# A GNN kernel on one core: number rows and ranks in PSUM, a masked source written by the sort, and another order of VectorE's loop in layer 0

**Profile.** The page is one execution under the profiler, slowest core; times in us unless marked ns, Lnnn a source line. Parts: engine busy times, 40 slices in busy tenths (PEclk is TensorE's granted clock), DMA queues, the critical chain, the costliest instruction groups (busy, mean ns, idle before and its releaser), DMA issues. The chain is left out here.

```text
span 8732.5 us, 207241 instructions
## 1 busy us (share of the span) xinstructions
PE 5685.3 (65%) x47384; PEld 4826.7 (55%) x47385; DVE 5337.5 (61%) x18392; ACT 4008.4 (46%) x12701; POOL 6175.8 (71%) x6748
## 2 busy tenths in 40 slices
PE   1777777777567777777774544555444488877777
PEld 0666666666366666666663444444444366657666
DVE  6655555555678888888887222222222377778888
ACT  4222222222266666666663222222222255558887
POOL 0777777777367777777772677777777766668887
PEclk9555555555699999999997555555555588889999
DMA  4222222222153333333332222222222233338887
GB/s 158 81 80 80 80 80 80 80 80 80 50 191 101 101 101 101 101 100 100 100 101 31 72 79 79 80 79 79 80 79 80 78 72 72 73 73 206 205 204 194
DMA packets 896745, 860.16 MB, mean 99 GB/s; under 512 B 351030, under 2 KB 750453, under 8 KB 896695
## 3 DMA queue, kind: packets, MB, share of 16 engines
q1 hardware_dynamic: 690972, 444.79, 19.7%
q0 software_dynamic: 184384, 386.29, 14.3%
q10 hardware_dynamic: 21338, 28.51, 0.9%
HBM read 529.46 MB, written 329.66 MB: 98 GB/s over the span
## 5 line engine op out<-in xcount | busy, mean ns | idle before, releaser
L1069 POOL DMA_INDIRECT layer_bt<-table_b,layer_row x1660 | 1574.0, 948 | 756.8 <-issue 536.0
L641 POOL DMA_INDIRECT rows_by_source<-sort_edge,sort_row_i x1612 | 1606.6, 997 | 684.4 <-issue 487.7
L1390 POOL DMA_INDIRECT rows_by_target<-send_msg,send_want x1660 | 1593.9, 960 | 652.7 <-issue 504.8
L1454 PE MATMUL send_ps_x<-lut_x,send_hot_t 128*128 x4980 | 871.5, 365 | 1034.2 <-ACT send_msg L1415 1022.2
L1454 PEld LDWEIGHTS send_ps_x<-lut_x,send_hot_t 128*128 128x128 bf16 x4980 | 648.1, 130 | 1213.3 <-issue 1142.5
L1434 DVE COPY send_msg<-send_ps_x 128x384 f32<-128x384 f32 x415 | 231.3, 557 | 1554.0 <-DMA rows_by_target<-send_msg,send_want 1554.0
L1819 POOL TENSOR_SCALAR target_hot<-iota,target_dest,target_weight 128x128 f32<-128x128 f32 x902 | 770.4, 861 | 129.5 <-DVE target_weight L1907 120.4
L1240 PE MATMUL layer_ps_ag<-lut,layer_hot_t 128*128 x4980 | 839.1, 275 | 31.2 <-issue 28.8
L561 PE MATMUL sort_ps_attr<-ident,sort_raw 128*65 128x128 f32 x1612 | 412.6, 406 | 627.7 <-ACT sort_attr_t L607 593.1
L1407 ACT ACTIVATE send_hot_t<-send_ps_hot 128x512 bf16<-128x512 bf16 x415 | 247.8, 597 | 1192.0 <-PE send_ps_hot L991 1192.0
L1547 POOL TENSOR_SCALAR weights_hot<-iota,weights_row 128x128 bf16<-128x128 f32 x902 | 586.8, 664 | 287.4 <-DMA weights_row<-rows_by_target 282.0
(11 more groups left out here) (241 smaller groups left out, 14341.7 us busy)
## 6 DMA issues: line engine op xcount, KB each, us to landing
target_msg<-rows_by_target SPq DMA_DIRECT2D x451, 256.0 KB, 3.7
layer_row<-rows_by_source SPq DMA_DIRECT2D x415, 268.0 KB
weights_row<-rows_by_target SPq DMA_DIRECT2D x451, 136.0 KB, 2.6
target_line<-sources_by_target SPq DMA_DIRECT2D x451, 128.0 KB, 3.4
sort_raw<-edge_attr SPq DMA_DIRECT2D x402, 140.0 KB, 2.2
layer_bt<-table_b,layer_row POOLq DMA_INDIRECT x1660
rows_by_target<-send_msg,send_want POOLq DMA_INDIRECT x1660, 2.4
rows_by_source<-sort_edge,sort_row_i POOLq DMA_INDIRECT x1612
```

What stands on the lines that cost most here:

```text
L641: nc.gpsimd.indirect_dma_start(c.rows_s[:, :], bass.IndirectOffsetOnAxis(row_i[:, q, 0, j:j + 1], 0), edge[:, q, j, :], None).then_inc(edg ...
L1069: nc.gpsimd.indirect_dma_start(bt[:, q, j, :], None, c.tab_b[0:pl.n, :], bass.IndirectOffsetOnAxis(row_i[:, q, j, DST:DST + 1], 0)).then_i ...
L1390: nc.gpsimd.indirect_dma_start(c.rows_d[:, :], bass.IndirectOffsetOnAxis(want[:, q, j:j + 1], 0), msg[:, q, j, :], None).then_inc(sent[q], 16)
L1454: last = t_.matmul(ps_x[t][:, j, 0:W], hot_t[:, t, j * P:(j + 1) * P], c.lut_x[:, bass.ds(blocks[j // UNIT[0]] * (3 * W) + k * W, W)], sta ...
```

**Timings so far.**

| what | us |
|---|---|
| time, median of 3 | 8731.23 |
| the profiled execution: its own time | 8734.29 |
| the profiled execution: span | 8732.5 |
| GpSimd busy / VectorE busy / TensorE busy | 6175.8 / 5337.5 / 5685.3 |
| sort, groups of 4 tiles | 403 |
| layer 0, groups of 4 tiles | 415 |
| layer 0, ScalarE's tanh to the last scale of one group (3005.14 to 3007.50) | 2.36 |
| layer 0, TensorE's look-up of one group (3004.60 to 3007.05) | 2.45 |
| layer 0, TensorE's sums of one group, busy | 1.06 |

**Task.**

```python
h = relu(layernorm(x))
# layer 0, for every edge
ni, nj = h[src], h[dst]
mask = edge_attr[:, 0:1] < 8
f = elu(concat([ni, nj, ni - nj, edge_attr[:, :65]]) @ Wf + bf) * mask
a = tanh((ni @ Wq) * (f @ Wk) * scale @ Wa)
s = exp(a) / exp(segment_sum(a, src))[src]
x = x + (h + segment_sum(s * f, src)) @ Wu + bu
# layer 1
h = relu(layernorm(x))
w = sigmoid(gelu(concat([h[src], h[dst]]) @ w1 + b1) @ w2 + b2)
deg = segment_sum(concat([w, ones]), concat([dst, nodes]))
norm = deg[src] ** -0.5 * w * deg[dst] ** -0.5
x = x + segment_sum((h @ conv_w)[src] * norm, dst) + (h @ conv_w) / deg + conv_b
```

**Modification.** In the sort, the row of block numbers (`iota`) that both one-hots compare with is copied once to a bank of PSUM; the ranks are formed in place in the PSUM bank of the prefix sums, so that TensorE waits for the rank product (`rank_b`) before it writes the bank again. The column of the row that held the first attribute, written by ScalarE, now holds the source's number times the mask, written by VectorE. In layer 0 `sources`, which formed that product, is gone; the four one-hots become one operation that reads the numbers 1 to 128 from PSUM; and VectorE's loop has a new order, with the one-hots and the four adds of the sums first.

```diff
-FIRST_ATTR, SRC_1, SRC_HI, DST_LO, DST, DROW = 128, 129, 130, 131, 132, 133
+MASKED, SRC_1, SRC_HI, DST_LO, DST, DROW = 128, 129, 130, 131, 132, 133
 SW = 134
 T_META = 4
...
     pl = Plan(n_nodes, n_edges, d, attr, Wf.shape[0] - 3 * d, w1.shape[1])
     nb, hid, ef = pl.nb, pl.hid, pl.ef
-    assert d == P == FIRST_ATTR
+    assert d == P == MASKED
     c = Shared()
...
         add = [s.bank(f"add{u}")[:, 0:2 * nb].rearrange("p (k n) -> p k n", k=2) for u in range(U)]
         ps_attr = s.bank("ps_attr")
+        ps_iota = s.bank("ps_iota")
         ps_y = [s.bank(f"ps_y{u}")[:, :].rearrange("p (g n) -> p g n", g=G) for u in range(2)]
...
         (row_cast, rank_a, rank_b, run_ready, hot_ready, prefix_ready, row_bits_b, row_bits_c, row_bits_e, row_ready,
-         fields_ready, filled_s, x_in, pool_step, attr_turned, attr_t_ready, first_ready, y_ready, y_out) = s.sems(
+         fields_ready, filled_s, x_in, pool_step, attr_turned, attr_t_ready, masked_ready, y_ready, y_out, iota_ready) = s.sems(
             "row_cast rank_a rank_b run_ready hot_ready prefix_ready row_bits_b row_bits_c row_bits_e row_ready "
-            "fields_ready filled_s x_in pool_step attr_turned attr_t_ready first_ready y_ready y_out")
+            "fields_ready filled_s x_in pool_step attr_turned attr_t_ready masked_ready y_ready y_out iota_ready")
         groups = C // G
         half_blocks = nb // SET // 2 * SET
...
                     wait(sp, attr_turned, at.g(1 - SLOTS))
-                    wait(sp, first_ready, at.g(1 - SLOTS))
+                    wait(sp, masked_ready, at.g(1 - SLOTS))
                     if at.last:
                         sp.dma_start(raw[:, q, 0:pl.peeled, :].rearrange("p g n -> p (g n)"),
...
                     wait(dve, prefix_ready, at.g(ahead + 1 - U))
                     hv = hot[:, u, :, :].rearrange("p k (g b) -> p k g b", b=nb)
-                    iota_v = c.iota[:, 0:nb].unsqueeze(1).to_broadcast([P, G, nb])
+                    iota_v = ps_iota[:, 0:nb].unsqueeze(1).to_broadcast([P, G, nb])
                     v.tensor_tensor(hv[:, 0, :, :], lo[:, 1, at.tiles(ahead)].unsqueeze(2).to_broadcast([P, G, nb]),
                                     iota_v, ALU.is_equal)
...
                     dve.wait_ge(prefix_ready, at.g(1))
                     wait(dve, run_ready, at.g(0))
-                    v.tensor_tensor(rank[:, u, :, :, :], pre[u][:, :, :].rearrange("p k (g b) -> p k g b", b=nb),
+                    before = pre[u][:, :, :].rearrange("p k (g b) -> p k g b", b=nb)
+                    v.tensor_tensor(before, before,
                                     run[:, :, :].unsqueeze(2).to_broadcast([P, 2, G, nb]), ALU.add).then_inc(rank_a, 1)
                     dve.wait_ge(rank_a, at.g(1))
                     v.tensor_tensor(run[:, :, :], run[:, :, :], add[u][:, :, :], ALU.add).then_inc(run_ready, 1)
                     v.tensor_tensor(rank[:, u, :, :, :].rearrange("p k g b -> p k (g b)"),
-                                    rank[:, u, :, :, :].rearrange("p k g b -> p k (g b)"), hot[:, u, :, :],
-                                    ALU.mult).then_inc(rank_b, 1)
+                                    pre[u][:, :, :], hot[:, u, :, :], ALU.mult).then_inc(rank_b, 1)
                     dve.wait_ge(rank_b, at.g(1))
                     v.tensor_reduce(row_f[:, u, :, :], rank[:, u, :, :, :], AX.X, ALU.add).then_inc(row_cast, 1)
...
                     wait(dve, edge_done[q], at.uses(SLOTS, 0, -1) * (16 * G))
+                    dve.wait_ge(raw_in[q], at.uses(SLOTS) * 16 + (16 if at.last else 0))
+                    v.scalar_tensor_tensor(edge[:, q, :, MASKED], raw[:, q, :, 0], 8.0, lo[:, 0, at.tiles()], ALU.is_lt,
+                                           ALU.mult).then_inc(masked_ready, 1)
                     v.tensor_tensor(row_i[:, q, :, :], row_b[:, u, :, :], row_e[:, u, :, :], ALU.bitwise_or).then_inc(row_ready, 1)
...
                         one_hot(at, 2)
+                v.tensor_copy(ps_iota[:, 0:nb], c.iota[:, 0:nb]).then_inc(iota_ready, 1)
+                dve.wait_ge(iota_ready, 1)
                 run_groups(dve, groups, 2, body, peel=1)
...
                     wait(pe, run_ready, at.g(1 - U))
+                    wait(pe, rank_b, at.g(1 - U))
                     t.matmul(pre[u][:, :, :], c.earlier_b[:, :], hot[:, u, :, :], start=True, stop=False)
                     for k in range(1, G):
...
                     wait(act, edge_done[q], at.uses(SLOTS, 0, -1) * (16 * G))
-                    nc.scalar.activation(edge[:, q, :, FIRST_ATTR], raw[:, q, :, 0], ACT.Copy).then_inc(first_ready, 1)
                     nc.scalar.activation(edge[:, q, :, SRC_1:DST],
                                          lo[:, :, at.tiles()].rearrange("p f g -> p g f"), ACT.Copy)
...
         row = s.sb("row", [P, 4, G, SW])
         row_i = row[:, :, :, :].bitcast(i32)
-        source = s.sb("source", [P, 4, G])
         hot = s.sb("hot", [P, 4, G, P])
         hot_t = s.sb("hot_t", [P, 2, G * P], bf16)
...
         ps_hot = s.bank("ps_hot")
         ps_sum = [s.bank(f"ps_sum{u}") for u in range(2)]
+        ps_iota = s.bank("ps_iota")
         row_in = [s.sem(f"row_in{q}") for q in range(4)]
         b_in = [s.sem(f"b_in{q}") for q in range(4)]
-        (fields_ready, source_ready, hot_ready, turned, hot_t_ready, ag_ready,
+        (fields_ready, iota_ready, hot_ready, turned, hot_t_ready, ag_ready,
          pre_ready, ex_ready, feat_ready, prod_ready, dot_ready, att_ready, e_ready, e_minus_ready, z_ready,
          sums_ready, added, gather_step) = s.sems(
-            "fields_ready source_ready hot_ready turned hot_t_ready ag_ready "
+            "fields_ready iota_ready hot_ready turned hot_t_ready ag_ready "
             "pre_ready ex_ready feat_ready prod_ready dot_ready att_ready e_ready e_minus_ready z_ready "
             "sums_ready added gather_step")
...
                     q = at.slot(4)
-                    wait(sp, source_ready, at.g(1 - 4))
+                    wait(sp, hot_ready, at.g(1 - 4))
                     wait(sp, fields_ready, at.g(1 - 4))
                     wait(sp, pre_ready, at.g(1 - 4))
...
                     v.tensor_reduce(dot[:, t, :], prod[:, t, :, :], AX.X, ALU.add).then_inc(dot_ready, 1)
-                def sources(at, ahead):
-
-                    q = at.slot(4, ahead)
-                    dve.wait_ge(row_in[q], at.uses(4, ahead) * 16)
-
-
-                    v.scalar_tensor_tensor(source[:, q, :], row[:, q, :, FIRST_ATTR], 8.0, row[:, q, :, SRC_1], ALU.is_lt,
-                                           ALU.mult).then_inc(source_ready, 1)
-
                 def hots(at, ahead):
                     q = at.slot(4, ahead)
                     wait(dve, sums_ready, at.g(ahead + 1 - 4))
-                    dve.wait_ge(source_ready, at.g(ahead + 1))
-                    for j in range(G):
-                        last = v.tensor_scalar(hot[:, q, j, :], c.iota1[:, :], source[:, q, j:j + 1], None, ALU.is_equal)
-                    last.then_inc(hot_ready, 1)
+                    dve.wait_ge(row_in[q], at.uses(4, ahead) * 16)
+                    v.tensor_tensor(hot[:, q, :, :], row[:, q, :, MASKED].unsqueeze(2).to_broadcast([P, G, P]),
+                                    ps_iota[:, 0:P].unsqueeze(1).to_broadcast([P, G, P]), ALU.is_equal).then_inc(hot_ready, 1)
                 def body(at):
...
                         blocks = load_blocks(dve, c, 0, at, 0, regs)
+                    if at.has(4):
+                        hots(at, 4)
+                    if at.has(0):
+                        for j in range(PER):
+                            add_sums(at, blocks, j)
                     if at.has(2):
                         limit_features(at, 2)
-                    if at.has(0):
-                        add_sums(at, blocks, 0)
+                    if at.has(3):
+                        arguments(at, 3)
                     if at.has(2):
                         products(at, 2)
-                    if at.has(0):
-                        for j in range(1, PER):
-                            add_sums(at, blocks, j)
-                    if at.has(4):
-                        hots(at, 4)
                     if at.has(2):
                         dots(at, 2)
-                    if at.has(3):
-                        arguments(at, 3)
-                    if at.has(5):
-                        sources(at, 5)
-
+
+                v.tensor_copy(ps_iota[:, 0:P], c.iota1[:, :]).then_inc(iota_ready, 1)
                 v.memset(c.acc[:, :], 0.0).then_inc(added, 1)
-                run_groups(dve, groups, 5, body)
+                dve.wait_ge(iota_ready, 1)
+                run_groups(dve, groups, 4, body)
                 dve.wait_ge(added, groups * PER + 1)
...
```

**Estimate beforehand.** The prediction took GpSimd's gathers and scatters to be near the pace in both stages. Savings of 60 us in the sort and 141 us in layer 0, together 201 us, less at the seams, gave 8535 us, range 8470 to 8640 us.

**Outcome.** The kernel now needs 2.3% less time.

The changed kernel takes 8529.84 us, the median of 4 runs (8529.05 to 8534.68), against 8732.51 us (8731.21 to 8738.31) for the kernel before: ratio 0.9768, 95% interval 0.9751 to 0.9785, 203 us less. The forecast was 8535 us.

The account below looks back on a forecast made before the run.

Parts of the forecast that it names:

- a gain of 60 us in the sort: Sort: undisturbed scatters fall from 997 ns to 0.96 us, 0.037 x 1612 = 60 us saved.
- 141 us in layer 0: Layer 0: the group time falls from 5.34 us to GpSimd's 5.0 us, 0.34 x 415 = 141 us saved.
- the two engines meeting at SBUF: Sort: a scatter starting under VectorE's rank product, which reads two SBUF tiles, takes 1.32 us instead of 0.96 us.
- GpSimd pace at 5.0 us: Layer 0: after the change GpSimd sets the period, 4 x (0.949 + 0.30) = 5.0 us per group.
- VectorE's own need: Layer 0: VectorE's loop then needs about 4.6 us per group, below GpSimd's 5.0 us.
- the prediction's own terms: Layer 0, from 5.34 us: 0.73 wait and 159 ns source go, one-hots 0.87 to 0.69, chained adds return 0.2.
- the 0.4 that the prediction counted with: Layer 0: margin between VectorE's need of about 4.6 us and GpSimd's pace of 5.0 us per group.
- The way to the slow side: Layer 0: sums queued behind PE's look-up delay the one-hots, period 5.87 us, 220 us slower, 8950 us; chance of slower 0.06.

**Why the prediction was right.**

The change took the kernel from 8732.51 to 8529.84 us. The forecast of 8535 us rested on a gain of 60 us in the sort and 141 us in layer 0. Measured from the first to the last scatter the sort went from 2096.7 to 2034.0 us (62.7 less); measured from the first to the last row load layer 0 went from 2205.0 to 2064.9 us (140.1 less).

**The main cause.** GpSimd, which issues four indirect DMAs per group of four tiles of edges, is held up less in the sort, and in layer 0 VectorE, which had paced the stage, now fits under GpSimd's pace. In layer 0 this is worth 140 us: a group took 5.33 us when VectorE's loop contained an idle wait of 0.73 us for ScalarE's exponential, and takes 4.99 us now, which is GpSimd's floor of four gathers of 0.944 us and four pauses of 0.30 us. In the sort it is worth 63 us: the mean scatter fell from 0.997 to 0.958 us, and 0.039 x 1612 = 63 us.

**Sort: right in mechanism and size.** The prediction read a scatter of 1.32 us, started under a product with two SBUF operands, as the two engines meeting at SBUF, and took the mean back to 0.96 us. With the ranks alone back in SBUF the sort took 48.7 us longer; a scatter that starts 0.16 us after such a product took 1.23 us, where the changed kernel has 0.96 us at 0.15 us. The Trainium skill says on the page "SBUF — State Buffer", section "Who interferes with whom", that a VectorE instruction with two inputs in SBUF contends with a GpSimd instruction that reads SBUF. The pair 1.23 and 0.96 us agrees. With the one-hots' number row alone back in SBUF the sort took 30.3 us longer. In both runs the scatters' busy time grew by just these amounts (1543.8 us in sum in the changed kernel, 1592.5 and 1574.1 in the two runs, 1606.6 in the kernel before), so the holding up accounts for the whole gain. Both moves are needed: in the kernel before hardly any scatter started under a one-hot with more than 0.13 us of it left (7 of 1612), but with the product's operand moved and the number row back in SBUF 345 do. That an operation on ScalarE became one on VectorE, and that TensorE now waits for the rank product, was not run alone; the sums above leave them no part of the gain. The operation lies off the path, since in the changed sort VectorE waits 423.3 us and ScalarE 1022.5 us of the 1400 us between 600 and 2000 us for scatters.

**Layer 0: right in the pace, one term too small.** The prediction let GpSimd pace at 5.0 us; 4.99 was measured. Two runs show that GpSimd paces. With a quarter of a microsecond of VectorE's work left out (the limit of half the columns) the time did not fall (0.9775 of the kernel before, against 0.9768), and VectorE's wait for gathers rose from 0.09 to 0.33 us per group. With the one-hots' numbers in SBUF, so that gathers were held up to 0.996 us, the stage took 84.7 us longer, about the whole 52 ns x 1660 = 86 us.

The term that was mis-sized is VectorE's own need, put at about 4.6 us. The sum behind it was wrong too: the prediction's own terms add to 5.34 - 0.73 - 0.16 - 0.18 + 0.2 = 4.47 us. Measured, the need is some 4.9 us: 4.99 less the 0.09 that VectorE waits for gathers, or 4.86 if the times from start to start of its operations are added without that wait. Two things were left out of the sum, and the timelines show them, first the kernel before, then the changed one:

```profile
3000.59 0.68 DVE L1160 SCALAR_TENSOR_TENSOR layer_prod<-layer_feat,layer_ps_ag 128x512 f32<-128x512 f32 x1
3001.18 1.15 DVE L1139 TENSOR_TENSOR acc<-acc,layer_ps_sum 128x129 f32 x3
...
3003.03 0.68 DVE L1168 TENSOR_REDUCE layer_dot<-layer_prod 128x4 f32<-128x512 f32 x1
3003.63 0.69 DVE L1146 TENSOR_TENSOR layer_ps_ag<-layer_ps_ag,layer_bt 128x512 f32<-128x512 f32 x1
```

```profile
3003.09 0.68 DVE L1166 SCALAR_TENSOR_TENSOR layer_prod<-layer_feat,layer_ps_ag 128x512 f32<-128x512 f32 x1
3003.80 0.69 DVE L1174 TENSOR_REDUCE layer_dot<-layer_prod 128x4 f32<-128x512 f32 x1
3004.53 0.69 DVE L1181 TENSOR_TENSOR layer_hot<-layer_row,layer_ps_iota 128x512 f32<-128x512 f32 x1
...
3008.81 0.69 DVE L1174 TENSOR_REDUCE layer_dot<-layer_prod 128x4 f32<-128x512 f32 x1
3009.99 0.69 DVE L1181 TENSOR_TENSOR layer_hot<-layer_row,layer_ps_iota 128x512 f32<-128x512 f32 x1 [0.49 <-issue]
```

The dots (`layer_dot`) now follow the products (`layer_prod`) directly and need their result, so the two no longer overlap: 0.71 us from start to start, where the next operation came after 0.59 before. And the head of the loop now stands between the dots and the one-hots: 0.73 us from start to start, and 1.18 us in every fourth turn, where the next operation came after 0.60 before; that is 0.24 us more per turn on average. Before, the head stood just ahead of the wait for the exponential, which covered most of it (the wait was some 0.69 us in most turns and 0.85 in every fourth). With 0.12 and 0.24 us more the sum is 4.83 us. Neither cost time, since the need is still under 4.99; but the margin was 0.1 us, not the 0.4 that the prediction counted with. That the forecast for layer 0 held to a microsecond is in this part luck.

**Order or cheaper one-hots?** Neither alone does it. With the old order and the single one-hot operation a group takes 5.13 us (0.20 less than before), with the new order and four one-hots 5.05 us (0.28 less). The masked source's operation is gone in both and was not put back alone; in the old order that gains nothing, because it only lengthens the wait: from the start of the arguments to the start of the limit a turn takes 1.48 us with it and without it. Added up, the two gains would bring VectorE to 5.33 - 0.48 = 4.85 us, an estimate that fits the need above; GpSimd stops the fall at 4.99, and 0.14 us per group, 58 us, are not had. The gain of the order alone was not the 0.73 us of the wait, because the four chained adds (1.58 us in one stretch, where 0.28 and 1.15 had been two), the dots behind the products and the head of the loop took most of the rest.

**The way to the slow side did not come.** The prediction feared that sums queued behind the look-up would hold the one-hots at the loop's head, with a period of 5.87 us. In the changed kernel TensorE does the sums ahead of the look-up of the same turn: the last scale of a group ends at 3001.90 us, its sums start at 3002.04, and the one-hots that need them only at 3004.53. The look-up comes after, and itself waits for VectorE's products (259.0 us in 1500). The kernel before had the same order on TensorE, with sums at 3003.67 us and the look-up at 3004.60, so its trace spoke against this way already.

**What to carry to other kernels.**

Where GpSimd's indirect DMAs set the pace, look at the long ones: if the maximum lies far above the median (1347 against 959 ns here), see which VectorE operation runs when a long one starts, and count its SBUF inputs. One operand in PSUM, for the product and for both one-hots, cost VectorE nothing here (559 ns either way for the product) and gave 63 us. Move it for every such operation that a scatter can come to start under, and not only for the one that the trace before shows. An engine's wait for its own product on a round trip through another engine is removed by putting independent work between, but the next engine's floor caps what that gives: work out the floor first (here four gathers and four pauses), and take no more out of the loop than reaches it. When operations change places, add up the loop from start to start: an operation that needs the result of the one just ahead of it no longer overlaps with it.

**What the runs showed of the hardware that was not expected.**

A scatter or gather that starts under one of the three larger operations with two SBUF inputs ends 0.81 to 0.83 us after that operation: rank product 618.62 and scatter 619.45, one-hot 646.27 and 647.10, layer 0's one-hots 3009.65 and gather 3010.46. An undisturbed scatter takes 0.96 us, so it seems to need what the other holds some 0.13 us after its start. With the one-hots in SBUF a second one-hot that began 0.17 us into a scatter at 610.18 us kept its 0.35 us. The operation that forms the masked source has two SBUF inputs as well, of 4 elements a partition, and did not hold up a scatter that started with it (timeline of the run with the ranks back in SBUF):

```profile
616.96 0.20 DVE L542 SCALAR_TENSOR_TENSOR sort_edge<-sort_raw,sort_lo 128x4 f32<-128x4 f32 x1 [1.36 <-DMA rows_by_source<-sort_edge,sort_row_i]
616.96 0.95 POOL L647 DMA_INDIRECT rows_by_source<-sort_edge,sort_row_i  x1 [0.30 <-issue]
```

An operation with one tile and a column of scalars, both in SBUF, holds up a gather a little: the 236 gathers of the kernel before that started under one of the four one-hots took 0.973 us on average, the others 0.944. That is about what the gathers' mean fell by (949 to 944 ns).

The holding up seems to go the other way too. In the changed kernel small VectorE operations with one input sometimes end with the scatter (timeline of the sort):

```profile
1002.71 0.96 POOL L647 DMA_INDIRECT rows_by_source<-sort_edge,sort_row_i  x1 [0.30 <-issue]
1002.89 0.17 DVE L526 CAST sort_row_a<-sort_row_f 128x8 int32<-128x8 f32 x1
1003.09 0.17 DVE L530 TENSOR_SCALAR sort_row_b<-sort_row_a 128x8 int32<-128x8 int32 x1
1003.17 0.17 DVE L532 TENSOR_SCALAR sort_row_c<-sort_row_a 128x8 int32<-128x8 int32 x1
1003.24 0.40 DVE L534 TENSOR_SCALAR sort_row_e<-sort_row_a 128x8 int32<-128x8 int32 x1
```

The one that starts 0.53 us into the scatter takes 0.40 us instead of 0.17 and ends at 1003.64, the scatter at 1003.67; the mean of this operation went from 164 ns before to 272. The section "Who interferes with whom" on the Trainium skill's page "SBUF — State Buffer" names cast and tensor_scalar as operations that can take the ports shared with GpSimd, when their operands meet its conditions; but its sentence that the pair is held "for the whole instruction" does not fit these rows, where the cast and two such operations run in the scatter's first 0.6 us unhindered. Here it cost nothing, since VectorE waits for the scatters afterwards anyway.
